# 3x3 attention: query and value convolutions beside the key's half steps

## The diff under test

The value weights also go into rows 0 to 63 of slot `1 + K` of the weights (a zero block before), and `wv` points there. Key steps s >= 3 use rows 64 to 127 alone. `qv_piece` becomes `q_piece` and `v_piece`, each issued ahead of the key step that `BESIDE` names; `K_ORDER` sets the order of the six key steps of a chunk. The bank order, `FILLS` and ScalarE's evacuations of the value change accordingly.

```diff
-        wq, wv, wk = weights[0:C, 0, :], weights[C:P, 0, :], weights[:, 1:1 + 2 * K, :]
+        wq, wv, wk = weights[0:C, 0, :], weights[0:C, 1 + K, :], weights[:, 1:1 + 2 * K, :]
...
-        WITH_V = list(ENTRIES)
-        WITH_V.insert(WITH_V.index(("tap", 15)), ("v", 0))
-        WITH_V.append(("v", 1))
+        WITH_V = [list(ENTRIES) for _ in range(2)]
+        WITH_V[0].append(("v", 4))
+        WITH_V[1].insert(WITH_V[1].index(("tap", 5)), ("v", 5))
+        WITH_V[1].insert(WITH_V[1].index(("tap", 7)), ("v", 6))
+        WITH_V[1].append(("v", 7))
...
-        FILLS = (0, 1, 0, 1, 1, 0, 1, 1, 0, 1, 0, 1, 1, 0, 0, 0, 0, 0)
+        FILLS = (0, 1, 0, 1, 1, 0, 1, 1, 0, 1, 0, 1, 1, 0, 1, 1, 0, 2)
+        UPPER_FIRST, UPPER_LAST, MIXED = (3, 4, 5, 0, 1, 2), (0, 1, 2, 3, 4, 5), (0, 1, 3, 4, 2, 5)
+        K_ORDER = (UPPER_FIRST, UPPER_FIRST, UPPER_LAST, UPPER_FIRST, UPPER_LAST, UPPER_LAST, MIXED, UPPER_LAST)
+        BESIDE = {(0, 3): ("q", 0), (0, 4): ("v", 0), (1, 3): ("q", 1), (1, 4): ("v", 1), (2, 3): ("v", 2),
+                  (2, 4): ("v", 3), (3, 3): ("q", 2), (3, 4): ("q", 3), (5, 3): ("q", 4), (5, 4): ("q", 5),
+                  (5, 5): ("v", 4), (6, 3): ("v", 5), (6, 4): ("v", 6), (7, 3): ("q", 6), (7, 4): ("q", 7),
+                  (7, 5): ("v", 7)}
...
             evacuate("k", 2)
+            evacuate("v", 2)
+            evacuate("v", 3)
 
             for u in range(QUARTERS):
                 last = u == QUARTERS - 1
                 if not last:
                     finish_q(2 * u + 2)
-                    evacuate("v", 2 * u + 2)
+                    if u == 1:
+                        evacuate("v", 4)
+                    if u == 2:
+                        evacuate("v", 7)
...
                 if not last:
                     finish_q(2 * u + 3)
-                    evacuate("v", 2 * u + 3)
                     evacuate("k", 2 * u + 3)
...
                     finish_x1(2 * u - 1)
+                if u == 1:
+                    evacuate("v", 5)
+                    evacuate("v", 6)
...
+            def v_piece(c):
 
                 pe.wait_ge(x_in[c % X_RING], 32 * (c // X_RING + 1))
                 if 2 <= c < 4:
                     pe.wait_ge(v_free, c - 1)
                 if c >= 4:
-                    free_spread_bank(c // 2 - 2, "v", c % 2)
...
+                    free_spread_bank(int(c > 4), "v", c)
                 for i in range(2):
                     v = nc.tensor.matmul(
                         ps[C * i:C * i + C, v_bank(c), :].rearrange("p (a b) -> p a b", b=W),
-                        wv, xw[C:P, c % X_RING, i, 0:CR, 1:1 + W], start=True, stop=True)
-                q.then_inc(q_done, 1)
+                        wv, xw[0:C, c % X_RING, i, 1:1 + CR, 1:1 + W], start=True, stop=True)
                 v.then_inc(v_done, 1)
 
             def k_piece(c, s):
 
-                if s == 0:
+                first, last_piece = s == K_ORDER[c][0], s == K_ORDER[c][-1]
+                if first:
...
+                if (c, s) in BESIDE:
+                    kind, n = BESIDE[c, s]
+                    if kind == "q":
+                        q_piece(n)
+                    else:
+                        v_piece(n)
                 row, col = s // K, s % K
+                rows = slice(0, P) if s < K else slice(C, P)
                 for i in range(2):
                     mm = nc.tensor.matmul(ps[C * i:C * i + C, CONV, :].rearrange("p (a b) -> p a b", b=W),
-                                          wk[:, s, :], xw[:, c % X_RING, i, row:row + CR, col:col + W],
-                                          start=(s == 0), stop=(s == 2 * K - 1))
+                                          wk[rows, s, :], xw[rows, c % X_RING, i, row:row + CR, col:col + W],
+                                          start=first, stop=last_piece)
...
-            qv_piece(0)
-            fill(6)
-            qv_piece(1)
-            fill(6)
+            fill(12)
...
                 if u == 0:
-                    qv_piece(2)
-                    qv_piece(3)
                     fill(6)
...
                         fill(FILLS[i])
-                        if i == 14:
-                            qv_piece(2 * u + 4)
-                        if i == 15:
-                            fill(1)
-                        if i == 17:
-                            fill(1)
-                            qv_piece(2 * u + 5)
-                            fill(2)
```

More of the change, by code:

```diff
@@ L287, in layer0_attention @@
         ENTRIES.insert(13, ("inverse", 1))
-        WITH_V = list(ENTRIES)
-        WITH_V.insert(WITH_V.index(("tap", 15)), ("v", 0))
-        WITH_V.append(("v", 1))
+        WITH_V = [list(ENTRIES) for _ in range(2)]
[3 more added lines that the diff above has]
+        WITH_V[1].append(("v", 7))
         HOLD = 16
         PRODUCT_AT = (2, 3, 5, 6, 8, 9, 11, 12, 13)
-        FILLS = (0, 1, 0, 1, 1, 0, 1, 1, 0, 1, 0, 1, 1, 0, 0, 0, 0, 0)
+        FILLS = (0, 1, 0, 1, 1, 0, 1, 1, 0, 1, 0, 1, 1, 0, 1, 1, 0, 2)
[5 more added lines that the diff above has]
+                  (7, 5): ("v", 7)}
         def entries(u):
-            return WITH_V if u < QUARTERS - 2 else ENTRIES
+            return WITH_V[u] if u < QUARTERS - 2 else ENTRIES
         def spread_bank(u, kind, i):
@@ L304, in v_bank @@
         def v_bank(c):
-            return SPREAD + c % 2 if c < 4 else spread_bank(c // 2 - 2, "v", c % 2)
+            return SPREAD + c % 2 if c < 4 else spread_bank(int(c > 4), "v", c)
         RCP_AT = 6
@@ L585, in _, with q_piece @@
         def _(pe):
-            def qv_piece(c):
+            def q_piece(c):
+                pe.wait_ge(x_in[c % X_RING], 32 * (c // X_RING + 1))
+                for i in range(2):
+                    q = nc.tensor.matmul(
+                        ps[C * i:C * i + C, QBANK + c % 2, :].rearrange("p (a b) -> p a b", b=W),
+                        wq, xw[0:C, c % X_RING, i, 1:1 + CR, 1:1 + W], start=True, stop=True)
+                q.then_inc(q_done, 1)
+            def v_piece(c):
                 pe.wait_ge(x_in[c % X_RING], 32 * (c // X_RING + 1))
@@ L610, in k_piece @@
                         pe.wait_ge(k_free, c)
+                if (c, s) in BESIDE:
[4 more added lines that the diff above has]
+                        v_piece(n)
                 row, col = s // K, s % K
+                rows = slice(0, P) if s < K else slice(C, P)
                 for i in range(2):
                     mm = nc.tensor.matmul(ps[C * i:C * i + C, CONV, :].rearrange("p (a b) -> p a b", b=W),
-                                          wk[:, s, :], xw[:, c % X_RING, i, row:row + CR, col:col + W],
-                                          start=(s == 0), stop=(s == 2 * K - 1))
-                if s == 2 * K - 1:
+                                          wk[rows, s, :], xw[rows, c % X_RING, i, row:row + CR, col:col + W],
+                                          start=first, stop=last_piece)
+                if last_piece:
                     mm.then_inc(k_done, 1)
-            todo = [(c, s) for c in range(CHUNKS) for s in range(2 * K)]
+            todo = [(c, s) for c in range(CHUNKS) for s in K_ORDER[c]]
             def fill(n):
@@ L650, in wait_entry @@
                 elif kind == "v":
-                    pe.wait_ge(v_free, 2 * u + 4 + i + 1)
+                    pe.wait_ge(v_free, i + 1)
                 else:
@@ L1424, in lay_out @@
         wk_rows[C:P, K + dx] = wk[:, 2, dx]
+    wk_rows[0:C, K] = a["L0_conv_wv"][:, :, 0, 0].T
     wqv = np.concatenate([a["L0_conv_wq"][:, :, 0, 0].T, a["L0_conv_wv"][:, :, 0, 0].T])[:, None]
```

## What the kernel has to compute

```python
q = relu(bn(conv(x, wq, 0)))          # 1x1
k = relu(bn(conv(x, wk, 1)))          # 3x3
v = bn(conv(x, wv, 0))                # 1x1
kp = (unfold_k(k) + pos).reshape(B, heads, cph, 9, H, W)      # 8 heads of 8 channels
attn = softmax((q.reshape(B, heads, cph, 1, H, W) * kp).sum(axis=2), axis=2)   # over 9 taps
out = (attn[:, :, None] * unfold_v(v)).sum(axis=3)
x1 = relu(bn(out.reshape(B, C, H, W)))
# layer 1: theta, phi, g = three 1x1 projections of x1 to 32 channels
# y = softmax(theta^T phi) g over all 4096 positions; result = Ww y + bw + x1
```

## The kernel as it stood

| what | value |
|---|---|
| runs | 592.87, 606.39, 607.4 us (median 606.39) |
| profiled execution | 593.62 us, span of its slowest core 591.8 us |
| PE busy | 564.4 us (95%) |
| DVE busy | 487.4 us (82%) |
| POOL busy | 403.0 us (68%) |
| ACT busy | 336.7 us (57%) |
| key steps L613 | 192 matmuls, 48.3 us busy |
| spans of the 8 cores | 588.2 to 591.8 us |

### One profiled run, no edit

How to read it: one execution, slowest core, us unless ns; L and a number is a source line. 1 busy time by engine, 2 the same in 40 slices (tenths; PEclk the granted TensorE clock), 3 DMA queues, 4 the chain that set the end, 5 groups by cost and what they waited for, 6 DMA issues and landing times.

```text
span 591.8 us, 10030 instructions; the slowest of 8 cores (588.2 to 591.8 us)
## 1 busy us (share of the span) xinstructions
PE 564.4 (95%) x3844; PEld 318.9 (54%) x3844; DVE 487.4 (82%) x744; ACT 336.7 (57%) x632; POOL 403.0 (68%) x234
## 2 busy tenths in 40 slices
PE   7999999788989999999999999999999999999996
PEld 2335445466765556566555565565565555655442
DVE  2289797999889978888788888888888788887995
ACT  2230322314214667776777676777676776766883
POOL 3027697898821649889888888889879888888200
PEclk8999999998997999999999999999999999999999
DMA  8611000001457397987989779798887979879300
GB/s 173 146 42 44 1 2 2 2 2 37 103 128 162 73 211 142 203 163 153 195 169 187 168 153 195 154 187 166 171 189 147 197 162 187 168 154 204 72 19 18
DMA packets 14879, 74.72 MB, mean 126 GB/s; under 512 B 2352, under 2 KB 2352, under 8 KB 7344
## 3 DMA queue, kind: packets, MB, share of 16 engines
q0 software_dynamic: 8208, 59.77, 50.2%
q1 hardware_dynamic: 6336, 14.05, 9.8%
q10 hardware_dynamic: 288, 0.27, 0.2%
HBM read 5.93 MB, written 2.10 MB: 14 GB/s over the span
## 4 chain that ended last, share of the span: by engine, by line
PE 79%; DVE 11%; ACT 4%; issue 3%; DMA 1%; POOL 1%; SPq 0%; DVEq 0%; ACTq 0%; POOLq 0%
PE ps L1143 20%; PE ps L1060 20%; PE ps L1036 18%; PE ps L613 6%; DVE tmax L1262 3%; ACT prob L1243 2%; DVE av L424 2%; PE ps L630 2%; DVE prod L379 2%; PE ps L661 2%; PE ps L1045 2%; DMA xw<-in_x 1%; PE ps L662 1%; PE ps L1080 1%; PE ps L1171 1%
## 5 line engine op out<-in xcount | busy, mean ns | idle before, releaser
L1262 DVE TENSOR_REDUCE tmax<-ps 128x1 f32<-128x512 f32 x512 | 313.8, 682 | 59.5 <-PE ps L1036 59.4
L1243 ACT ACTIVATE prob<-ps 128x512 f32<-128x512 f32 x512 | 265.0, 616 | 79.2 <-PE ps L1143 75.7
L1036 PE MATMUL ps<-ph,th 96*128 96x512 f32 x512 | 210.0, 412 | 1.4 <-DVE tmax L1262 0.5
L1143 PE MATMUL ps<-th,ph 100*128 100x512 f32 x480 | 198.5, 415 | 1.0 <-ACT prob L1243 0.3
L1143 PEld LDWEIGHTS ps<-th,ph 100*128 100x128 f32 x480 | 91.0, 190 | 77.5 <-issue 36.9
L1060 PE MATMUL ps<-prob,gt 128*32 128x512 f32 x1024 | 123.3, 598 | 0.1
L1036 PEld LDWEIGHTS ps<-ph,th 96*128 96x128 f32 x512 | 98.2, 192 | 25.1 <-DVE tmax L1262 7.7
L947 POOL TENSOR_TENSOR quads_late<-prob 128x2048 f32<-128x2048 f32 x14 | 64.3, 4595 | 16.6 <-ACT prob L1243 16.6
L565 POOL TENSOR_TENSOR acc<-acc,av 128x512 f32<-128x512 f32 x49 | 63.4, 1293 | 16.8 <-DVE av L424 12.0
L1060 PEld LDWEIGHTS ps<-prob,gt 128*32 128x32 f32 x1024 | 26.9, 109 | 58.0 <-issue 33.6
L947 POOL TENSOR_TENSOR quads_early<-prob 128x2048 f32<-128x2048 f32 x8 | 36.5, 4568 | 31.4 <-ACT prob L1243 31.4
(11 more groups left out here) (115 smaller groups left out, 532.1 us busy)
## 6 DMA issues: line engine op xcount, KB each, us to landing
quads_late<-prob POOLq DMA_DIRECT2D x28, 1024.0 KB, 8.5
quads_early<-prob POOLq DMA_DIRECT2D x15, 1024.0 KB, 7.8
quads_first<-prob POOLq DMA_DIRECT2D x14, 1024.0 KB, 8.5
xw<-in_x SPq DMA_DIRECT2D x16, 297.0 KB, 5.4
out_dram<-osb SPq DMA_DIRECT2D x8, 256.0 KB, 2.0
th<-kp SPq DMA_DIRECT2D x16, 64.0 KB, 2.0
ph<-kp SPq DMA_DIRECT2D x16, 64.0 KB, 2.0
th<-kp SPq DMA_DIRECT2D x2, 512.0 KB, 8.4
```

Source lines behind the costliest of these rows:

```text
L1036: nc.tensor.matmul(ps[:, ring_bank("slot", n), :], th[j][0:KR, q0:q0 + P], ph[j][0:KR, (k // 4) * CH:(k // 4 + 1) * CH], start=True, stop= ...
L1143: nc.tensor.matmul(ps[:, score_bank(n), :], ph[j][0:KR + ROWS, t * P:(t + 1) * P], th[j][0:KR + ROWS, cols], start=True, stop=True).then_i ...
L1243: nc.scalar.activation(prob[:, prob_slot(g, t), :], ps[:, score_bank(MT * g + t), :], ACT.Exp).then_inc(exp_done, 1)
L1262: nc.vector.tensor_reduce(tmax[:, m % 2, k % 4, k // 4:k // 4 + 1], ps[:, ring_bank("slot", n), :], AX_X, ALU.max).then_inc(max_free, 1)
```

## On the chip

Slower: a run takes 1.6% more time than it did.

| | before | after |
|---|---|---|
| runs, median | 593.25 us (8 runs, 592.23 to 607.4) | 602.53 us (8 runs, 601.29 to 602.82) |
| profiled execution | 593.62 us | 602.71 us |
| span of the slowest core (3 in both) | 591.8 us | 600.9 us |
| cores, lowest to highest span | 588.2 to 591.8 us | 596.3 to 600.9 us |
| mean granted clock of core 3 | 0.987 | 0.974 |

The change makes the kernel slower: ratio 1.0157, 95% interval 1.0145 to 1.0169, that is +9.3 us. The forecast was 598.5 us, +5.4 us on 593. Some executions of most of these kernels show a mean clock near 0.94 or lower on two or more cores and take 2% or more longer (two of the three first times of before, and most runs in and beside the first four experiments), so beside a time stands the mean span of the cores with a mean clock of 0.965 or more, called the mean core, with the number of cores counted in brackets.

The account below looks back on a forecast made before the run. TensorE alone was to set the pace for 24 us, then serial hand-overs at each quarter's end. -1.0 + 3.3 + 3.3 + 0.7 - 0.9 = +5.4 us, from 592.87 us, near the profiled 593.62: 598.5 us, range 594 to 612.

Parts of the forecast that it names:

- The start gains one group: Kernel start: two query/value groups leave the path, but one filled the 1.0 us key evacuation wait; gain 1.0 us.
- The hiding itself works: TensorE: eight separate query/value groups, 1.05 us by the gap from 18.06 to 19.11, are hidden beside half steps.
- Each hand-over +3.3 us: Ends of first two quarters: value chunks 4 and 7, evacuated first, move the exponential from 72.43 to about 75.7 us.
- Bank waits of the two values among the taps: Second quarter: two value chunks put in among the taps add about 0.7 us of bank waits.
- GpSimd, less behind after a longer hand-over: After the second hand-over: GpSimd, less behind, may give back 0.9 us.
- The step that failed: First hand-over: the query/value group at 73.81 lies beside it; no term for TensorE's clock stands in the sum.
- The other outcome that was named: Hand-overs: ScalarE gets the value before the subtraction ends, none grows, start saves two groups; 591 us, faster given 0.04.

Follow-up runs that it names:

- the first four experiments: Value evacuated late (mean core 592.07 us) and five zero matmuls (595.45), each on the changed kernel; half rows (591.06) and value ahead (596.88), each on the kernel before.

## Afterwards

### Why the kernel became slower, and where the prediction went wrong

The main cause is one wait in ScalarE's program order. The value chunk that is computed with a quarter's last key step waits, by its PSUM bank, for the product of tap 16, which VectorE makes only behind maximum and subtraction; ScalarE must evacuate it before the exponential. Each of the two hand-overs (from the maximum to the low part of the exponential, all in series) took 9.8 us instead of 7.05, which is 5.5 us of the kernel's 9.3. Evacuating the value behind the high part alone brought them back to 7.05 us and the mean span of the cores from 598.0 to 592.1 us; adding the order alone to the kernel before made them 9.8 us there and cost 7.0 us. The second cause is TensorE's clock behind the hand-overs, which the prediction left out; it made up 2.5 us on the mean of the 8 cores and 3.7 us on the slowest.

- **The start gains one group, -1.0 us, since the second query/value group used to fill the wait for the key's evacuation: right.** From the first convolution matmul to the first maximum took 58.6 us before and 57.65 us after on most cores, -0.94 us; core 3, whose first matmuls ran at clock 0.50 in both executions, took 60.23 and 59.26 us. TensorE now idles 0.93 us between the first two key chunks. The 1.22 us that core 3 gained up to the first maximum holds 0.25 us of an earlier first input.
- **The hiding itself works: right.** Query and the key's half step run at once (starts at 68.39 and 68.40 us), and where a key step took the place of a group near the quarter's end, that place takes 1.02 us as before (1.03 us). The Trainium skill, page "TensorE: Matmul & The Clock Gate", section "Part 3: Packing small matmuls — row/col tiling", says that matmuls on different parts of the array run concurrently; the trace agrees, and shows that before's query and value, also on different rows, did so already. TensorE's busy time fell by 3.4 us, and little of it had been on the path.
- **Each hand-over +3.3 us, because the value's evacuation holds up the exponential: right mechanism, 2.74 us measured.** The exponential did start 3.17 us later after the maximum. Once the value is late, the subtraction is finished for both halves, so the two exponentials take 1.25 instead of 1.35 us together, and the two low parts 2.67 instead of 2.99 us. That gives 0.4 us back.
- **Bank waits of the two values among the taps, +0.7 us: 1.14 us measured.** With zeros in the hand-overs to keep the clock up, and the value evacuated late, the second quarter took 26.98 us, with these two values moved to its end 25.83 us, and before 25.78 us.
- **GpSimd, less behind after a longer hand-over, gives back 0.9 us: wrong.** Behind hand-overs of 9.8 us and with the clock at 1.00 throughout, the second quarter took 25.78 us (a core of the kernel before with the order added) and the third 22.14 us (a core of the changed kernel with matmuls of zeros), those of before (25.78 and 22.14). A later start gave nothing back.
- **The step that failed: the sum stopped at the hand-over, and put TensorE's own speed behind it at nothing.** The prediction set down the query/value group that TensorE computed during the hand-over as lying beside it, at no price. That work was what kept the clock up. Relative to the maximum, TensorE now ended its key steps 1.9 us earlier and began its spreads 2.7 us later, so on core 3 it idled 5.28 us at one stretch instead of 0.67, and came back at 1.2 GHz. With five matmuls of zeros in the gap and nothing else changed the clock stayed up and the second quarter took 26.92 us; without them it took 28.08 to 29.42 us by core, so the clock cost 1.2 to 2.5 us there, 1.8 on average. In the third quarter it cost 0.67 us: 22.80 to 22.82 us against 22.14, on cores without the second fall described next.
- **Part of core 3's loss is not the change's.** Its third quarter took 23.37 us because the clock fell once more in mid-quarter (129 to 132.6 us). The kernel before has the same fall on four of its 8 cores, where the quarter takes 22.7 instead of 22.14 us; core 3 happened to be free of it before and not after. These are 0.57 us of the 9.1.
- **Either cause of idle time was enough for the fall.** With the exponential early again and TensorE's new program the idle time was 2.53 us, and the clock fell on six of six cores; with the exponential late and TensorE's old program it was 3.42 us, and it fell on three of four. So putting the evacuation back did not give the clock back: the second quarter still took 28.48 us on average against 28.70.

The sum with the measured terms, on core 3: -1.2 (start) + 2.7 + 2.75 (hand-overs) + 1.1 (bank waits) + 2.5 (clock, second quarter) + 1.2 (clock, third quarter, both falls) = +9.1 us. The forecast of +5.4 us lacked the clock (3.7) and had GpSimd's 0.9 too much in its favour; the hand-overs were 1.1 us too dear and the bank waits 0.4 us too cheap: 5.4 + 3.7 + 0.9 - 1.1 + 0.4 = 9.3, less the 0.2 us that the start brought more. On the average of the cores the same terms, without the fall that is not the change's, give -0.94 + 5.47 + 1.15 + 1.78 + 0.67 = +8.13 us; the mean spans of 598.01 and 589.85 us differ by 8.16. The measured 602.5 us lies in the range, 594 to 612, by the range's width and not by its reasons: no part of it stood for a term of the clock. The forecast's 598.5 us stood under 606.39 us, the median of before's first three times; counted from the later median of 593.25 us the forecast was slower by 0.9%, the kernel by 1.6%. The other outcome that was named, ScalarE getting the value before the subtraction ends, did not occur on any core: all have hand-overs of 9.8 us.

### What to carry to other kernels

When work moves on one engine, ask for every item that another engine takes in program order: when is it ready now, and what stands behind it in that engine's queue? Hiding work beside other work on TensorE gains only where TensorE ends the wait, and where it removes the last filler of a serial hand-over it can halve the clock for what follows; price an idle stretch by the microseconds it adds and by those that TensorE then works at half speed. Here the change was worth having (-1.3 us on the mean span of the cores) with the evacuations behind the exponential, the values at the quarter's end and a few matmuls of zeros in the gap. And look at all cores before explaining one: how long the clock stays down differs by core, and the time is that of the slowest.

### What the runs showed of the hardware

- The clock fell to 0.50 with an idle stretch of 5.28 us (the changed kernel) and with one of 2.53 us (the same with the value evacuated behind the high part), and stayed at 1.00 through 3.42 us on core 2 while core 4 fell, in the same execution of the same program with the same work ahead of it. In the third quarter of the kernel before it fell on four of 8 cores where no idle piece was longer than 1.33 us. The length of an idle stretch alone didn't decide it. The Trainium skill, page "TensorE: Matmul & The Clock Gate", section "What's actually happening", says that the clock is either full or half, by how busy the engine has lately been, and that the number of slow matmuls differs between runs of one kernel; the windows shown here agree with the first (1.00 and 0.50), and show the second between the cores of one execution (2 and 4).
- A fall cost about 0.4 us for each microsecond that TensorE worked at half clock in the second quarter: in the changed kernel the clock was back 3.0 to 6.0 us after the end of the low part, by core, and the quarter was 1.2 to 2.5 us longer. How long the idle stretch had been made no such difference: after 2.53 us of it a fall cost 1.2 to 2.4 us.
- A fall can be free. In the kernel before with the value ahead of the exponential, two cores lost the clock for 3.4 us from 1.3 and 1.9 us behind the second hand-over, and their third quarter took 22.13 us, as with the clock at 1.00.
- Five matmuls of zeros, 4.56 us of TensorE together, kept the clock at 1.00 through the second quarter on six of six cores, and the mean span of the cores was 2.6 us shorter for them.
- Work on VectorE and GpSimd in these quarters was so steady that, at equal clock, a quarter repeated within 0.02 us on all 8 cores (26.98 to 27.00 us); a difference of 1 us in a stretch is seen there, while it drowns in whole-kernel times.
